# Two chained recurrences on eight cores: column tiles of 64 on TensorE, a loop over a whole sweep, and other queues and engines for the small work

**Profiler page.** One profiled execution on the slowest core, in us unless ns is written; L12 is line 12 of the kernel. 1 busy time (PEld: TensorE's weight loads), 2 busy tenths in 40 slices (PEclk: granted clock), 3 DMA queues, 4 the chain that ended last, 5 costly groups with the idle time before them and its releaser, 6 DMA issues.

```text
span 96.5 us, 9226 instructions; the slowest of 8 cores (94.9 to 96.5 us)
## 1 busy us (share of the span) xinstructions
PE 76.7 (79%) x4172; PEld 64.8 (67%) x4172; DVE 69.2 (72%) x363; ACT 55.7 (58%) x300; POOL 9.5 (10%) x27
## 2 busy tenths in 40 slices
PE   4998099888859798897798798878987978789760
PEld 1277099767758677777587687666867867778650
DVE  0035024799768897697987877988779889878992
ACT  1522036977847576676576766756757755655550
POOL 3001000687000000000000000000000002112110
PEclk9999975999999999999999999999999999999999
DMA  0896000000000000000000000000000000011011
GB/s 14 220 225 196 7 7 7 0 0 3 10 7 0 0 0 0 0 0 0 0 3 0 3 0 0 0 0 0 0 0 0 0 0 3 0 54 54 0 54 54
DMA packets 2026, 2.23 MB, mean 23 GB/s; under 512 B 352, under 2 KB 1504, under 8 KB 2016
## 3 DMA queue, kind: packets, MB, share of 16 engines
q1 hardware_dynamic: 1584, 1.90, 7.2%
q10 hardware_dynamic: 432, 0.20, 0.8%
HBM read 1.58 MB, written 0.52 MB: 22 GB/s over the span
## 4 chain that ended last, share of the span: by engine, by line
PE 31%; DVE 27%; ACT 21%; issue 12%; DMA 6%; ACTq 1%
PE acc L209 30%; DVE gated L446 15%; ACT h L404 9%; ACT gate L350 8%; DMA x_cols<-x_dram 6%; DVE mixed L451 5%; DVE mixed L453 2%; ACT ends L404 2%; DVE moves L485 1%; ACT gate L348 1%; DVE h L488 1%; DVE z L442 1%; PE mixed L209 1%; DVE agreeing L500 1%; ACT h L329 1%
## 5 line engine op out<-in xcount | busy, mean ns | idle before, releaser
L209 PE MATMUL acc<-h,wh_sb 128*32 128x64 f32 x1440 | 29.8, 222 | 3.2 <-issue 3.1
L209 PE MATMUL acc<-h,w1h_sb 128*32 128x64 f32 x1152 | 23.6, 222 | 10.7 <-ACT h L404 6.1
L209 PE MATMUL acc<-z,w1z_sb 128*32 128x64 f32 x1344 | 27.9, 223 | 1.2 <-issue 0.6
L209 PEld LDWEIGHTS acc<-h,w1h_sb 128*32 128x32 f32 x1152 | 17.8, 109 | 16.4 <-ACT h L404 12.5
L209 PEld LDWEIGHTS acc<-h,wh_sb 128*32 128x32 f32 x1440 | 24.5, 112 | 4.2 <-issue 3.4
L209 PEld LDWEIGHTS acc<-z,w1z_sb 128*32 128x32 f32 x1344 | 22.0, 111 | 3.3 <-DVE z L442 2.2
L446 DVE TENSOR_TENSOR gated<-gate,z 128x64 f32<-128x64 f32 x80 | 15.7, 237 | 11.1 <-ACT gate L350 10.2
L350 ACT ACTIVATE gate<-acc 128x64 f32<-128x64 f32 x70 | 11.9, 221 | 11.7 <-PE acc L209 10.7
L404 ACT ACTIVATE h<-mixed 128x64 f32<-128x64 f32 x62 | 11.4, 224 | 10.3 <-DVE mixed L451 8.7
L323 ACT ACTIVATE acc<-xw 128x128 f32<-128x128 f32 x44 | 12.5, 285 | 5.3 <-PE acc L209 5.1
L442 DVE TENSOR_TENSOR z<-x_cols,h 128x128 f32<-128x128 f32 x42 | 12.3, 294 | 1.5 <-ACT warm L375 1.3
(11 more groups left out here) (55 smaller groups left out, 46.8 us busy)
## 6 DMA issues: line engine op xcount, KB each, us to landing
out_dram<-out_cols SPq DMA_DIRECT2D x3, 128.0 KB, 1.9
wx_sb<-wx_dram SPq DMA_DIRECT2D x1, 256.0 KB, 3.3
wh_sb<-wh_dram SPq DMA_DIRECT2D x1, 256.0 KB, 5.5
w1z_sb<-w1z_dram SPq DMA_DIRECT2D x1, 256.0 KB, 6.9
w1h_sb<-w1h_dram SPq DMA_DIRECT2D x1, 256.0 KB, 7.2
x_cols<-x_dram SPq DMA_DIRECT2D x1, 192.0 KB, 6.6
x_cols<-x_dram SPq DMA_DIRECT2D x1, 128.0 KB, 4.8
x_cols<-x_dram ACTq DMA_DIRECT2D x1, 128.0 KB, 5.7
```

The costliest lines, as they stand in the source:

```text
L209: last = nc.tensor.matmul(out[QUAD * j:QUAD * (j + 1)], w[:, c, o * P + QUAD * j:o * P + QUAD * (j + 1)], rows, start=start, stop=False, s ...
```

**Starting point.**

| | us |
|---|---|
| time, median of 3 runs | 98.29 (97.86 to 98.43) |
| profiled execution, its own time | 98.27 |
| span of the profiled execution, slowest of 8 cores | 96.5 (94.9 to 96.5 over the cores) |
| PE busy / LDWEIGHTS busy / VectorE / ScalarE / GpSimd busy | 76.7 / 64.8 / 69.2 / 55.7 / 9.5 |
| chain that ended last, by engine | PE 31%, DVE 27%, ACT 21%, issue 12%, DMA 6% |
| mean granted TensorE clock of the slowest core | 0.982 |

**Computes.**

```python
def layer0(x, h0, Wx, Wh, b):            # x: (4, 512, 256), h0: (4, 256)
    xw = jnp.einsum('ntd,dh->nth', x, Wx) + b
    def step(prev_h, xw_t):
        next_h = jnp.tanh(xw_t + prev_h @ Wh)
        return (next_h, next_h)
    ...
def layer1(h_t, z, W, b, alpha):
    Wh, Wz = W[:, :D], W[:, D:]
    def step(h, z_t):
        gate = jax.nn.sigmoid(h @ Wh.T + z_t @ Wz.T + b)
        h_new = jnp.tanh(h * (1.0 - alpha) + gate * z_t)
        return (h_new, h_new)
    ...
x = x + layer0(x, cond, Wx, Wh, b)
x = x + layer1(cond, x, W, b1, alpha)
```

**Change tried.** Block products are issued as two matmuls of 64 weight columns. TensorE's first eight steps are written out, and the loop has four iterations over a sweep of eight steps. The short vectors stand in front of x in one tensor and come with its first transfer; the x transfers are cut and ordered otherwise, and the weights `wh` come second on their queue. The slopes of the first steps move from GpSimd to ScalarE (squares) and VectorE (products, made up during steps 3 to 6 of layer 1), and the copies of z in the last sweep move to ScalarE, where the other sweeps have a square.

```diff
-QUAD = 32
+TILE = 64
...
-        x_cols = sb("x_cols", [P, STEPS, NC, CHUNKS])
-        vectors_sb = sb("vectors_sb", [P, 4 * NC])
-        bias0_cols, bias1_cols, alpha_cols, cond_cols = (vectors_sb[:, i * NC:(i + 1) * NC] for i in range(4))
+        x_sb = sb("x_sb", [P, VECTORS + STEPS * NC * CHUNKS])
+        x_cols = x_sb[:, VECTORS:].rearrange("p (k c r) -> p k c r", c=NC, r=CHUNKS)
+        bias0_cols, bias1_cols, alpha_cols, cond_cols = (x_sb[:, i * NC:(i + 1) * NC] for i in range(4))
...
+        def square_place(u):
+            return early_squares[u + 1][:, :, :] if u < FULL - 1 else squares[:, u % 2]
...
-        x_banks = {
-            (5, 1): mixed[:, 0, :], (6, 1): acc0[0], (7, 1): acc0[1], (0, 1): mixed[:, 1, :],
-            (1, 1): acc1[1][:, 0, :], (2, 1): acc1[1][:, 1, :], (3, 2): acc1[0][:, 0, :],
-        }
-
-        def x_place(k, steps):
-            return x_banks[k, steps][:, 0:steps * NC * CHUNKS].rearrange("p (k o r) -> p k o r", o=NC, r=CHUNKS)
+        x_banks = [mixed[:, 1, :], acc1[1][:, 0, :], acc1[1][:, 1, :], acc1[0][:, 0, :], acc1[0][:, 1, :], mixed[:, 0, :], acc0[0], acc0[1]]
+
+        def x_product(k):
+
+            return x_banks[k][:, 0:NC * CHUNKS].rearrange("p (o r) -> p o r", o=NC)
+
+        def x_part(tile, begin, end):
+
+            return tile[:, VECTORS * (begin > 0) + begin * NC * CHUNKS:VECTORS + end * NC * CHUNKS]
...
             sp.dma_start(wx_sb[:, :, :], wx).then_inc(wx_loaded, DMA_INC)
-            sp.dma_start(x_cols[:, 1:3], x[:, 1:3]).then_inc(x_loaded[6], DMA_INC)
             sp.dma_start(wh_sb[:, :, :], wh).then_inc(wh_loaded, DMA_INC)
-            sp.dma_start(x_cols[:, 5:8], x[:, 5:8]).then_inc(x_loaded[2], DMA_INC)
+            sp.dma_start(x_part(x_sb, 3, 5), x_part(x, 3, 5)).then_inc(x_loaded[0], DMA_INC)
+            sp.dma_start(x_part(x_sb, 5, 8), x_part(x, 5, 8)).then_inc(x_loaded[2], DMA_INC)
             sp.dma_start(w1z_sb[:, :, :], w1z).then_inc(w1z_loaded, DMA_INC)
             sp.dma_start(w1h_sb[:, :, :], w1h).then_inc(w1h_loaded, DMA_INC)
...
             pool.memset(idle[:, :], 0.0).then_inc(idle_ready, 1)
             pool.memset(ones[:, :], 1.0).then_inc(cleared, 1)
-            pool.wait_ge(leak_made, 2 + STEPS.bit_length() - 1)
-            nc.gpsimd.tensor_copy(early[:, :, :], leak_steps[:, :].unsqueeze(2).broadcast_to([P, NC, CHUNKS - 1])).then_inc(early_steps, 1)
-            for u in range(-1, FULL - 1):
-                state = h1[1][:, :, 1:CHUNKS] if u == -1 else h1[u % 2][:, :, 0:CHUNKS - 1]
-                pool.wait_ge(h1_known, NC * (u + 2))
-                nc.gpsimd.tensor_tensor(early_squares[u + 1][:, :, :], state, state, ALU.mult).then_inc(early_squared, 1)
-                pool.wait_ge(early_squared, u + 2)
-                pool.wait_ge(early_steps, 2 * (u + 1) + 1)
-                nc.gpsimd.tensor_tensor(early_squares[u + 1][:, :, :], early_squares[u + 1][:, :, :], early[:, :, :], ALU.mult).then_inc(early_steps, 1)
-                pool.wait_ge(early_steps, 2 * (u + 1) + 2)
-                nc.gpsimd.tensor_tensor(early[:, :, :], early[:, :, :], early_squares[u + 1][:, :, :], ALU.subtract).then_inc(early_steps, 1)
-            for k in range(STEPS):
-                pool.wait_ge(gate_ready, gates(LAST + k - 1) + 1)
-                nc.gpsimd.tensor_copy(out_cols[:, k, :, :], z[k % 2][:, :, :]).then_inc(z_kept, 1)
...
             def product(out, rows, w, c, o, start=False):
-                for j in range(P // QUAD):
-                    last = nc.tensor.matmul(out[QUAD * j:QUAD * (j + 1)], w[:, c, o * P + QUAD * j:o * P + QUAD * (j + 1)], rows,
+                for j in range(P // TILE):
+                    last = nc.tensor.matmul(out[TILE * j:TILE * (j + 1)], w[:, c, o * P + TILE * j:o * P + TILE * (j + 1)], rows,
                                             start=start, stop=False, skip_group_check=True)
                 return last
...
-            def multiply_x(k, steps):
-                bank = x_place(k, steps)
+            def multiply_x(k):
                 for o in range(NC):
                     for c in range(NC):
-                        last = product(bank[:, :, o, :], x_cols[:, place(k):place(k) + steps, c, :], wx_sb, c, o, start=o == c == 0)
+                        last = product(x_product(k)[:, o, :], x_cols[:, place(k), c, :], wx_sb, c, o, start=o == c == 0)
                 last.then_inc(x_multiplied, 1)
...
-            def two_steps(multiply=product):
-                for i in range(2):
-                    recur1(i, NC * i, multiply)
-                    pe.wait_ge(z_ready, i + 1)
-                    multiply_z(i + 1, False, multiply)
-                    pe.wait_ge(h0_fed, i + 1)
-                    recur0(i + LAG, None, multiply)
-                pe.sem_inc(h0_fed, -2)
-                pe.sem_inc(z_ready, -2)
-                pe.sem_inc(h1_ready, -2 * NC)
+            def full_step(u, fed, multiplied, states, multiply=product):
+                recur1(u, states, multiply)
+                pe.wait_ge(z_ready, multiplied)
+                multiply_z(u + 1, False, multiply)
+                pe.wait_ge(h0_fed, fed)
+                recur0(u + LAG, None, multiply)
+
+            def full_steps(steps, multiply=product):
+                for i in range(steps):
+                    full_step(i, i + 1, i + 1, NC * i, multiply)
+                pe.sem_inc(h0_fed, -steps)
+                pe.sem_inc(z_ready, -steps)
+                pe.sem_inc(h1_ready, -NC * steps)
...
-            multiply_x(5, 1)
+            multiply_x(5)
             pe.wait_ge(x_loaded[6], DMA_INC)
-            multiply_x(6, 1)
-            multiply_x(7, 1)
-            pe.wait_ge(x_loaded[0], DMA_INC)
-            multiply_x(0, 1)
+            multiply_x(6)
+            multiply_x(7)
             pe.wait_ge(wh_loaded, DMA_INC)
             pe.wait_ge(xw_ready, 1)
             recur0(-2, 0)
-            multiply_x(1, 1)
+            pe.wait_ge(x_loaded[0], DMA_INC)
+            multiply_x(0)
             pe.wait_ge(xw_ready, 2)
             recur0(-1, NC)
+            multiply_x(1)
             pe.wait_ge(x_loaded[2], DMA_INC)
-            multiply_x(2, 1)
-            multiply_x(3, 2)
-            pe.wait_ge(w1z_loaded, DMA_INC)
-            with pe.Fori(0, BEGUN // 2):
-                for t in range(2):
-                    pe.wait_ge(h0_fed, t + 1)
-                    recur0(t)
-                    pe.wait_ge(z_ready, t + 1)
-                    multiply_z(t - 1, alone=True)
-                pe.sem_inc(h0_fed, -2)
-                pe.sem_inc(z_ready, -2)
-            pe.wait_ge(h0_fed, 1)
+            multiply_x(2)
+            for t in range(BEGUN):
+                pe.wait_ge(h0_fed, t + 1)
+                recur0(t)
+                if t == 0:
+                    pe.wait_ge(w1z_loaded, DMA_INC)
+                elif t == 1:
+                    multiply_x(4)
+                pe.wait_ge(z_ready, t + 1)
+                multiply_z(t - 1, alone=True)
+                if t == 0:
+                    multiply_x(3)
+            pe.wait_ge(h0_fed, BEGUN + 1)
             recur0(BEGUN)
-            pe.sem_inc(h0_fed, -1)
             pe.wait_ge(w1h_loaded, DMA_INC)
-            with pe.Fori(0, (STEPS1 - FULL) // 2):
-                two_steps()
+            for u in range(FULL, STEPS):
+                full_step(u, u + LAG + 1, u + 3, NC * (u - FULL))
+            pe.sem_inc(h0_fed, -(STEPS + LAG))
+            pe.sem_inc(z_ready, -(STEPS + 2))
+            pe.sem_inc(h1_ready, -NC * (STEPS - FULL))
+            with pe.Fori(0, SWEEPS - 1):
+                full_steps(STEPS)
             count_agreed()
             pe.wait_ge(told, 1)
             with if_again(pe):
                 with pe.Fori(0, CHUNKS):
                     with if_again(pe):
                         with pe.Fori(0, STEPS // 2):
-                            two_steps(whole_product)
+                            full_steps(2, whole_product)
...
             def square(u):
-                nc.scalar.activation(squares[:, u % 2], state1(u)[:, :, :], ACT.Square).then_inc(squared, 1)
-
-            act.dma_start(x_cols[:, 0:1], x[:, 0:1]).then_inc(x_loaded[5], DMA_INC)
-            act.dma_start(vectors_sb[:, :], vectors).then_inc(vectors_loaded, DMA_INC)
-            act.dma_start(x_cols[:, 3:5], x[:, 3:5]).then_inc(x_loaded[0], DMA_INC)
+                if u == -1:
+                    to, state = early_squares[0][:, :, 0:CHUNKS - 1], h1[1][:, :, 1:CHUNKS]
+                else:
+                    to, state = square_place(u), state1(u)[:, :, :]
+                nc.scalar.activation(to, state, ACT.Square).then_inc(squared, 1)
+
+            act.dma_start(x_part(x_sb, 0, 1), x_part(x, 0, 1)).then_inc(x_loaded[5], DMA_INC)
+            act.dma_start(x_part(x_sb, 1, 3), x_part(x, 1, 3)).then_inc(x_loaded[6], DMA_INC)
...
                 act.wait_ge(summed0, NC * (t + AHEAD - 1) + 1)
-                if t < 3:
```

(131 more changed lines are left out.)

**Estimate beforehand.** The prediction took the ring PE, ACT, DVE to pace the sweeps, with TensorE's back edges and a code wait at the start as losses: 98.3 - 4.8 - 2.3 - 1.4 - 0.4 + 0.8 = 90.2 us, range 87.5 to 95.

**Effect.** Run time went down by 7.3%.

The changed kernel took 90.97 us (median of 4 runs, 89.99 to 91.31) beside 98.12 for the kernel before; the ratio is 0.927, 95% interval 0.9225 to 0.9316. The span of the profiled execution fell from 96.5 to 89.4 us.

What follows compares the result with a forecast made beforehand.

Steps and rivals of the forecast that it cites:

- its largest term: TensorE's loop over a whole sweep: three edges, 1.0 us, less in each of four sweeps, about 0.8 before; 4.8 saved.
- what their smaller code would save at the start: Tiles of 64 halve the instructions, so the wait for code comes after the transfers: 2.3 us off, 1.4 for the clock.
- TensorE's back edges: Loop ends in the sweeps: four per 15.33 us sweep, one hidden behind VectorE's scan; a step across one takes 1.97, not 1.68.
- the ring: The cycle PE (TensorE), ACT (ScalarE), DVE (VectorE), said to set the pace in the sweeps; 1.68 us a step inside an iteration.
- nothing for the ring itself: Tiles of 64 in the sweeps: 12 records of twice the width take the same 0.59 us as 24, so no gain.
- a body of eight steps would not stay: TensorE's instruction store: three back edges stand 2.65 us each with low clock, 12 in all, time 102; slower given 0.10.
- a stand of 2.65 us in the middle of a product: TensorE at the start, nothing shown to wait for; read as a wait for program code behind data transfers, 2.3 off.
- a granted clock of 0.59 behind it: Low clock in 14 to 17 us, after TensorE's stand; expected to stay up in the changed kernel, 1.4 us off.
- the vectors: Short vectors that come with x at the start: 0.4 us gained.
- four squares on ScalarE: Extra work on ScalarE, already busy for 8.41 of 11 us in 17 to 28 us: 0.8 us given back.
- 0.8 was forecast: Part of the 4.8 us for edges: about 0.8 saved in the steps before the four sweeps.
- GpSimd's copies of z in the last sweep: Moved to ScalarE, where it squares in the other sweeps; said to cost nothing more.

**Why the prediction was right, and where it was not.**

**The sum held, with its largest term put to the wrong cause.** The forecast was 90.2 us, and the changed kernel took 90.97 us, and 90.14 us in a second comparison. It gave 4.8 us to TensorE's loop over a whole sweep and the written-out steps ahead of it, and to the tiles of 64 only what their smaller code would save at the start (3.7 us with the clock). The main cause of the measured gain is the tile width: the kernel before with tiles of 64 alone, its two-step loops kept, took 0.935 of its time (interval 0.926 to 0.944), where the whole change takes 0.927 (0.9225 to 0.9316). On the median core it gave 7.1 of the 8.1 us gained up to the verdict on the states. That the total came near was in part luck, as misses cancelled: on the slowest cores of the two profiles the start gained 1.7 us less than forecast, what follows it gained 5.4 us where 4.8 was forecast, and the forecast booked the sweeps' gain on the loop alone.

**The pace of the sweeps was read rightly.** The forecast took TensorE's back edges as the only loss in a sweep of 15.33 us and 14.3 us as its length without them. It became 14.28. With tiles of 32 kept and the loop over four steps, so half the edges, a sweep took 14.53 to 14.64 us, and with tiles of 32 and a resident body of eight steps 14.24: the wider tile does not speed the ring. Those parts of the reasoning stand.

**The step that failed: tiles of 64 bring "nothing for the ring itself", and only the loop form takes the edges off it.** The products of the ring did keep their 0.59 us, but tiles of 64 hide most of the edges too. With two-step loops a sweep took 14.52 to 14.61 us. From the end of the tanh's first half to the product, an edge has 0.07 to 0.10 us at two of three places in a sweep and 0.27 to 0.30 at the first, against 0.34 to 0.54 with tiles of 32, and 0.05 where there is no edge. So once the tiles are 64 wide, which takes 0.76 of the 1.05 us off a sweep, the loop over a sweep gives the other 0.29, about 1 us over the kernel. A likely reason, which no run isolates, is this. With tiles of 32 a product of 256x256 is 64 matmul and load instructions that TensorE takes in 0.45 us, 7 ns each, so the end of the step may be issued only just before it executes, with the semaphore work and the branch behind it. With half the instructions in about the same time the branch could be passed while TensorE still works, before the next state is ready. The Trainium skill, TensorE: Matmul & The Clock Gate, section "Architectural detail: the array is 16× 32×32, not 1× 128×128", states a TensorE queue of 64 entries: by that, as an estimate, tiles of 32 can have one product in hand and tiles of 64 two. The edges agree in direction; no record here shows how full the queue is.

**The sweep loop is not separable from the tiles.** The changed kernel with tiles of 32 again took 109.37 us, 1.10 of the kernel before. Its loop body has 1,536 matmul and load records. On core 4 TensorE stood for 1.1 to 1.7 us after every 128 matmul records with their 128 loads, 3.45 to 3.73 us from one such point to the next, until the body had been fetched once; then the stands ended. In each of these stretches one packet of 16,384 bytes came on the code queue, 2.2 to 2.6 us ahead of the stand's end, and from 57.87 to 72 us, in the second pass through the body, none came. A step has 96 matmul records with tiles of 32, so 128 are used up in 128 / 96 x 1.68 = 2.2 us, faster than code arrives; with tiles of 64 they last 4.5 us. The written-out start paid as well: the first product with `w1h` came at 26.8 us on the median core, in the kernel before at 22.7. The forecast had feared that a body of eight steps would not stay in TensorE's instruction store and each back edge would fetch again. With tiles of 64, so 768 records, nothing of the kind showed. With tiles of 32 another thing showed: a body of 1,536 stays, but its first pass runs at the pace of the fetch. The Trainium skill, Runtime: NRT & Kernel Launch, section "Instruction fetch mechanics", states refills in blocks of 256 instructions and 2,048 instructions of room for TensorE, and the trace agrees with both as far as it goes: stands 256 instructions apart, and 1,536 that stay. That section's warning that a taken branch to a target outside a window of two pages forces a fetch does not hold here once the body is in: the second pass, six blocks of 256 records, had no code packet from 57.87 to 72 us, and the one at 72.65 came with no stand.

**The start: the right stand, sized from the slowest core.** The forecast took off 2.3 us for a stand of 2.65 us in the middle of a product and 1.4 us for a granted clock of 0.59 behind it, 0.4 for the vectors, and put back 0.8 for four squares on ScalarE: 3.3 net before the first product with `w1h`. Measured there: 1.6 us on the slowest cores (23.75 to 22.11), 2.4 on the median core (22.66 to 20.24). The stand was a wait for code, as forecast. From 9.48 to 12.14 us, the stand itself, the transfers of core 4 have one packet of code, which starts at 9.72:

```profile
q8 instruction: 1, 0.02, 2.2%
```

In the kernel before every core has two or three such stands, of 0.64 to 2.65 us, each at one of the same three points of the program; the first two points lie 127 matmul records apart. Core 6 of the kernel before, TensorE's records up to 27 us with "issue" as the cause of the wait:

```profile
15.01 0.37 PE L209 MATMUL acc<-z,w1z_sb 128*32 128x64 f32 x11 [1.45 <-issue]
...
16.58 0.65 PE L209 MATMUL acc<-h,wh_sb 128*32 128x64 f32 x32 [0.25 <-issue]
...
19.29 0.66 PE L209 MATMUL acc<-h,wh_sb 128*32 128x64 f32 x32 [0.18 <-issue]
...
26.45 0.44 PE L209 MATMUL acc<-z,w1z_sb 128*32 128x64 f32 x17 [0.93 <-issue]
```

The first and the last are waits for code and the two between are back edges of the first loop; in the changed kernel, and in the kernel before with tiles of 64 alone, no core has any of either that is over 0.10 us. The last of the stands, 0.64 to 0.93 us on every core, was missed by the forecast as a separate item, and with the edges around it makes the 1.1 us gained between the first product with `w1h` and VectorE's scan at the end of the first sweep, where 0.8 was forecast. In this profiled execution the low clock belonged to core 4 alone, which the page had picked as the slowest: its mean granted clock was 0.982, the other seven had 0.994 or more. It reached the first product with `w1h` 1.1 us after the median core, stand and clock together. So the 1.4 us were a price on one core here and no gain on the rest. It is not rare, though: over 13 further executions of the kernel before, 23 of 104 cores had a mean clock under 0.99, with a median span of 96.2 us against 95.6 for the others, and in eight of the changed kernel none of 64 had.

**What the change gave back at the start, and the forecast did not have.** Two x products moved from ahead of layer 0's steps to between them, and VectorE adds their bias before it forms the z that TensorE waits for. From the first full tanh of layer 0 to the second and third takes 1.63 and 2.21 us in the changed kernel, on every core, and 1.06 and 1.17 to 1.20 with tiles of 64 alone: 1.6 us lost, for a first full tanh that comes at 11.04 in place of 11.89 on the median core. This is read from the traces; the products were not moved back in a run. The four squares, feared at 0.8, cost nothing that shows: the next four steps take 5.6 us in the kernel before and in the changed one. ScalarE had waited 0.3 to 0.4 us for VectorE's mix in three of them, and with GpSimd's work gone VectorE's first mix of each of these steps takes 0.28 us in place of 0.44. The vectors, 0.4, gave nothing that shows either: the first tanh came at 6.07 in place of 6.34 us on the slowest cores, but TensorE's next product waited for x or was busy. Neither the squares nor the vectors were put back alone in a run. With the transfers in the old order, vectors still ahead of x, the kernel took 90.09 us, so the new order gave nothing.

**GpSimd's copies of z in the last sweep.** The forecast said that they cost nothing on ScalarE. They gave something: from the scan at the end of the fourth sweep to the verdict on the states takes 16.1 us with tiles of 64 alone and 15.4 us in the changed kernel with a two-step loop, 0.7 less; what differs there is the place of the copies. In the kernel before, VectorE's two gate products of a step take 0.45 us from the start of the first to the end of the second in that sweep, and 0.36 in the others; in the changed kernel they take 0.36 in the last sweep too. Eight steps of 0.09 us make the 0.7.

**What to carry to other kernels.**

Count the instructions that an engine takes in a step and not only its busy time. With 64 records in a product of 0.45 us, a loop's back edge cost 0.3 to 0.5 us in the open, and code that ran for the first time went at the pace of its fetch, 256 records in about 3.5 us; with half the records of twice the width, most of both was gone. A longer loop body takes edges away but must be fetched once: with tiles of 32, four steps in place of two made the kernel 1.8% faster, and eight, with the start written out as well, 10% slower. And read a stand or a low clock on all cores, and in more than one execution, before it goes into a sum: the slowest core of one profile has its own accident in it.

**What the runs showed of the hardware.**

- Code arrives on TensorE at 256 records (128 matmuls with their loads) in 3.45 to 4.00 us over all cores, in the first pass through the loop body of the changed kernel with tiles of 32. It comes in single packets of 16,384 bytes, the next one starting 1.05 to 1.2 us after TensorE went on (core 4). What was fetched once stays, 1,536 records at least.
- Two matmuls of 64 fp32 weight columns take about as long as four of 32: on the ring a product of 256x256 with 64 columns goes every 0.45 to 0.47 us with tiles of 32 and every 0.47 to 0.51 with tiles of 64, and 24 or 12 records hold the chain for 0.59 us.
- GpSimd's copies slow VectorE: two gate products take 0.45 us in the sweep with the copies and 0.36 in the others.
- TensorE can run at little more than half its pace while the granted clock reads 1.00, as on core 5 of the changed kernel, below.

Core 5's timeline of weight loads (start, duration, in brackets the idle time before) has two x products in 1.79 us, 0.9 each, and later two in 1.02, 0.5 each:

```profile
7.05 1.79 PEld L198 LDWEIGHTS acc<-x_sb,wx_sb 128*64 128x64 f32 x32 [1.28 <-DMA x_sb<-x_dram]
...
11.05 1.02 PEld L198 LDWEIGHTS acc<-x_sb,wx_sb 128*64 128x64 f32 x32
```

The busy times of the stretch with the slow ones, PEclk third from the end:

```profile
5.00:9.50 4.50, 3.40 (x62) 3.21 (x64) 0.71 (x5) 0.52 (x2) 0.00 (x0) 1.00 0.66 197
```

Cores 1, 3 and 5 had waited 0.48 to 1.10 us for x before their products, the other cores 0.24 us or less, and they end 1.3 to 2.3 us after the others. That the wait caused the slow pace is not shown.
